# Early loads of x split over two issue queues, and the weight and bias loads moved back

## The edit

ScalarE's queue issues the odd batch of each of the first four pairs, ahead of its other work. SyncE's queue issues their even batches, then both batches of all later pairs. The weights and the bias are issued on SyncE's queue when seven pairs (p = 0 to 6) have been issued, not two.

```diff
+    BY_SCALAR = 4
...
             for p in range(PAIRS):
-                for b in range(2):
+                for b in range(1 if p < BY_SCALAR else 2):
                     if p >= XPAIRS:
                         sp.wait_ge(s_h, 2 * (p - XPAIRS) + 1 + b)
                     sp.dma_start(xin[:, p % XPAIRS, b, :], x[2 * p + b, :, :]).then_inc(s_x[p % XPAIRS][b], 16)
-                if p == 1:
+                if p == BY_SCALAR + 2:
                     sp.dma_start(w_sb[:, :], weight).then_inc(s_weight, 16)
                     sp.dma_start(bias_sb[:, :], bias_col).then_inc(s_weight, 16)
...
         @block.scalar
         def _(act):
+            for p in range(BY_SCALAR):
+                act.dma_start(xin[:, p, 1, :], x[2 * p + 1, :, :]).then_inc(s_x[p][1], 16)
             act.wait_ge(s_const, 2)
             act.activation(dmax[:, 3:4], eps_sb[:, :], ACT.Sqrt)
```

## The computation

```python
def _L0_gnn_ref(x, weight, bias, gumbel):
    xp = jnp.transpose(x, (2, 0, 1))                 # x: (64, 128, 1024) f32
    x_avg = xp.mean(axis=1)
    x_norm = x_avg / jnp.maximum(jnp.linalg.norm(x_avg, axis=-1, keepdims=True), 1e-12)
    sim = (x_norm @ x_norm.T + 1.0) * 0.5
    adj = (sim.reshape(-1) + gumbel[:, 0] > 1.0 - sim.reshape(-1) + gumbel[:, 1]) # as n x n
    ...                                              # graph: W from adj, common neighbours; Wn normalised
    xw = jnp.einsum('nbt,to->nbo', xp, weight)
    out = jnp.einsum('sd,sbt->dbt', Wn, xw) + bias
    return jnp.transpose(out, (1, 2, 0))
h = jnp.maximum(_layernorm(x, axis=-1), 0.0)
x = x + _L0_gnn_ref(h, adj, L0_gnn_bias, L0_gnn_gumbel)
```

## Where the time went without the edit

| | us |
|---|---|
| time, median of 3 (lowest, highest) | 302.03 (302.0, 302.53) |
| profiled execution: its time | 301.36 |
| its span on the slowest core | 299.8 |
| spans of the 8 cores | 297.2 to 299.8 |
| VectorE, TensorE, GpSimd, ScalarE busy | 236.6, 233.7, 184.5, 147.3 |
| chain that ended last: DMA of x, of the span | 25% |

### Its profile

How to read it: one execution, slowest core, us unless ns; L and a number is a source line. 1 busy time by engine, 2 the same in 40 slices (tenths; PEclk the granted TensorE clock), 3 DMA queues, 4 the chain that set the end, 5 groups by cost and what they waited for, 6 DMA issues and landing times.

```text
span 299.8 us, 3982 instructions; the slowest of 8 cores (297.2 to 299.8 us)
## 1 busy us (share of the span) xinstructions
PE 233.7 (78%) x997; PEld 158.0 (53%) x997; DVE 236.6 (79%) x453; ACT 147.3 (49%) x178; POOL 184.5 (62%) x106
## 2 busy tenths in 40 slices
PE   0009798889885589298999458994899999999992
PEld 0004255544541134294565326882687787787882
DVE  1788998889898789627959999699967867867846
ACT  1038789889987595132657770540404214214310
POOL 2018877668766599953104797359296966965651
PEclk9999999999999979759999965699599999999998
DMA  7999999999999999970000000004210323323411
GB/s 187 318 322 333 351 346 295 317 339 355 331 344 284 340 333 286 283 253 0 2 0 3 1 0 2 0 1 101 113 70 35 105 72 105 105 72 105 121 55 70
DMA packets 14277, 50.64 MB, mean 169 GB/s; under 512 B 1712, under 2 KB 2096, under 8 KB 13232
## 3 DMA queue, kind: packets, MB, share of 16 engines
q1 hardware_dynamic: 14256, 50.40, 52.2%
HBM read 46.20 MB, written 4.19 MB: 168 GB/s over the span
## 4 chain that ended last, share of the span: by engine, by line
PE 36%; DMA 25%; DVE 16%; issue 11%; POOL 5%; ACT 4%; SPq 2%; DVEq 0%; ACTq 0%; POOLq 0%
DMA stream<-x 25%; PE ps L1149 25%; POOL node_sums L410 5%; DVE w_low L790 2%; PE ps L1110 2%; PE ps L1061 2%; ACT stream L490 2%; PE ps L1031 2%; DVE node_sums L735 2%; PE ps L998 1%; DVE graph_tmp L777 1%; SPq L354 1%; PE ps L1008 1%; PE ps L1015 1%; DVE xres L777 1%
## 5 line engine op out<-in xcount | busy, mean ns | idle before, releaser
L679 DVE BATCH_NORM_STATS2 stats<-stream 128x6 f32<-128x512 f32 x128 | 84.0, 677 | 18.5 <-DMA stream<-x 17.9
L410 POOL TENSOR_TENSOR node_sums<-node_sums,stream 128x1024 f32<-128x1024 f32 x26 | 61.4, 2361 | 21.3 <-ACT stream L490 19.4
L490 ACT ACTIVATE stream<-stream,shift,rstd 128x1024 f32<-128x1024 f32 (+1 forms) x55 | 64.2, 1217 | 12.3 <-DVE shift L669 10.9
L971 PE MATMUL ps<-stream,ident 128*128 128x512 f32 x112 | 55.3, 623 | 16.9 <-ACT stream L490 16.8
L971 PEld LDWEIGHTS ps<-stream,ident 128*128 128x128 f32 x112 | 19.8, 194 | 47.0 <-issue 46.9
L464 POOL TENSOR_TENSOR total<-total,columns 128x512 f32<-128x512 f32 x15 | 22.7, 1515 | 24.5 <-DVE total L924 24.5
L1149 PE MATMUL ps<-w_diff,h_digits 128*128 128x512 f32 x128 | 34.3, 413 | 3.3 <-DVE h_digits L850 3.3
L1149 PE MATMUL ps<-w_low,h_digits 128*128 128x512 f32 x120 | 30.5, 396 | 1.9 <-DVE w_low L790 1.2
L1149 PE MATMUL ps<-w_high,h_digits 128*128 128x512 f32 x128 | 31.5, 390 | 0.0
L1149 PEld LDWEIGHTS ps<-w_diff,h_digits 128*128 128x128 f32 x128 | 25.5, 201 | 9.5 <-issue 4.1
L971 PE MATMUL ps<-own,ident 128*128 128x512 f32 x16 | 10.2, 798 | 23.0 <-ACT own L490 23.0
(11 more groups left out here) (118 smaller groups left out, 383.5 us busy)
## 6 DMA issues: line engine op xcount, KB each, us to landing
stream<-x SPq DMA_DIRECT2D x64, 512.0 KB, 15.6
stream<-gumbel SPq DMA_DIRECT2D x8, 1024.0 KB, 12.2
xres<-x SPq DMA_DIRECT2D x8, 512.0 KB, 5.1
out<-xres SPq DMA_DIRECT2D x15, 256.0 KB, 2.1
out<-xres SPq DMA_DIRECT2D x2, 128.0 KB, 1.9
w_sb<-weight SPq DMA_DIRECT2D x1, 64.0 KB, 7.5
bias_sb<-bias SPq DMA_DIRECT2D x1, 0.5 KB, 9.1
```

Of the source, the lines that this page charges most:

```text
L410: pool.tensor_tensor(hsum[:, :], hsum[:, :], h_of(p, 0), ALU.add).then_inc(s_pool_sum, 1)
L490: act.activation(h_of(p, b)[:, cols], xin[:, p % XPAIRS, b, cols], ACT.Relu, bias=shift[:, n:n + 1], scale=rstd[:, n:n + 1]).then_inc(s_h, 1)
L679: return dve.bn_stats(stats[:, t % 2, c // 2, 6 * f:6 * f + 6], xin[:, p % XPAIRS, b, half(f)])
L971: return pe.matmul(ps[:, f, :], ident[:, :], h_of(p, 1)[:, half(f)], start=p == 0, stop=True, skip_group_check=True)
```

## On the chip

The edit cost 0.52% of the run time.

| | us |
|---|---|
| after, median of 20 runs (lowest, highest) | 303.15 (300.99, 309.82) |
| before, median of 20 runs beside it | 301.37 (300.56, 317.91) |
| ratio, 95% interval | 1.0052 (1.0028 to 1.0076) |
| profiled execution after, and its span on the slowest core | 304.28, 302.7 |
| spans of its 8 cores | 296.8 to 302.7 |

A forecast was written before the change was run, and what follows sets the result against it. The prediction took transfers of x to bind the kernel up to about 104 us, with spare engine time only at the start. Filling 0.8 us of it gave 302.03 - 0.8 = 301.2 us, range 299.6 to 302.9 us.

The forecast's parts named there:

- the move put at nothing: Behind the seventh pair: the 64.5 KB of weights and bias cost the same engines about as much as in their old place.
- The step from one core to the time: From start to end: a shift of 0.8 us passes to the last x batch, relu, gumbel loads and the kernel's end.
- The second queue fills 0.8 us of the start's shortfall: From 5 to 10 us: the second queue fills a third to a half of the 754 KB (2.1 us) shortfall, 0.8 us.
- the start of the memory itself: From 5 to 10 us: what the second queue leaves of the 2.1 us shortfall is the memory starting up.
- The way to the other side: Interleaved queues delay the first batch, small rows break the full stream: VectorE 1 us later, 303.0 us; slower by over 0.2%: 0.17.
- The stage of x is bound by its loads: Up to about 104 us: transfers of x bind, DMA engines 90% busy or more from 7.5 us, at about 320 GB/s.
- The weights and the bias still came in time: Behind the seventh pair: both loads land well before TensorE wants them at 38.5 us.
- ScalarE's four issues were hidden: At the start: ScalarE's four issues are hidden, as its first real work comes at 14.7 us.

## Looking back

### Why the prediction was wrong

**The outcome.** Forecast was 301.2 us (299.6 to 302.9), faster by over 0.2% with a chance of 0.52 and slower by over 0.2% with one of 0.17. Measured was 303.15 us beside 301.37 us, a ratio of 1.0052 (1.0028 to 1.0076): slower, and just above the range.

**The main cause.** The price is in taking the weights and the bias away from behind the second pair. With that move alone the kernel took 304.66 us where the kernel before took 303.48 us (1.0042, interval 1.0022 to 1.0062), and the mean of the 8 cores rose by 1.23 us. With the split over two queues alone it took 303.33 us against the same 303.48 us (0.9994, 0.9963 to 1.0024). Three kernels left the two loads in their old place and added none: the split alone, VectorE held back alone, and the split begun only when the first batch had landed. Their ratios were 0.9994, 1.0002 and 0.9992, each with 1 in its interval. Wherever neither load stood there, the interval lay above 1: 1.0052 and, measured a second time, 1.006 with the whole change, 1.0042 with the move alone, and 1.0038 (1.0009 to 1.0067) with the loads taken out of the stream of x altogether.

**The step that failed: the move put at nothing.** The prediction had the two loads "cost the same engines about as much" behind the seventh pair as behind the second; alone, the move cost 1.18 us in the medians. In bytes its reason was true: by 100 us the mean core had moved 31,700 KB before and 31,810 KB after. But a batch is usable when the last of its 16 shares is there. In the two profiles of the changed kernel that last share lagged 3.5 us or more behind the middle one on 2 and 3 of the 8 cores at batch 60 of the 64, with the move alone on 6 (up to 6.6 us); in the one profile of the kernel before the lag was 2.6 us at most. Over 72 core traces of nine kernels (all but the two that issued each small load four times) the span goes with the landing of the last share of the last batch (correlation 0.82, 0.90 us of span per us) and much less with the middle share's (0.39); taken within each kernel these are 0.73 and 0.21. A stream at full bandwidth can thus deliver later without moving less. The prediction also left out the issuing: the two small issues held SyncE for 1.61 and 2.95 us on the slowest core of the changed kernel, where they had taken 0.53 and 0.51 us. That this costs time isn't shown; the kernel with both loads out of the stream lost as much without it.

**The step from one core to the time.** I summed along one core. The time is the slowest core's: in the second comparison of the whole change the mean of the cores rose by 0.39 us, and the slowest core's distance from the mean grew from 1.34 to 2.76 us. Most of the measured loss is that distance.

**"The second queue fills 0.8 us of the start's shortfall": wrong.** The whole gain of the sum hung on it: the engines had moved 1071 KB from 5 to 10 us on one core, 754 KB less than at 365 GB/s, and a third to a half of that was to be won. Nothing was: 2082 KB by 10 us before and 2086 KB after in the mean of the cores, and the split alone had the ratio 0.9994 (0.9963 to 1.0024). The shortfall of the first 10 us is therefore not a matter of how many queues feed the engines. This agrees with the Trainium skill, DMA: Bandwidth & Descriptors, section "Issuing engines are not separate DMA queues": loads issued by either engine end up interleaved on the same 16 DMA engines. That the rest of the shortfall is "the start of the memory itself", as the prediction had it, no run tests.

**The way to the other side came near the number by luck.** It named a late first batch with VectorE starting about 1 us later, small rows that break up a full stream, and 303.0 us, a time outside the stated range. The first batch was late, and by more (first statistics at 7.6 us in the mean of the cores, 5.1 us before), but no cost of that shows: with VectorE alone held back to 9.8 us the kernel took 303.2 us against 303.48 us (1.0002, 0.9977 to 1.0027). Its other half, that the small rows break up a stream that ran full, doesn't hold as put: with the move alone the DMA engines' share stayed at 0.97 or more in every window of 4 us from 16 to 104 us, and taking the two loads out of the stream altogether was slower too.

**What held.** The stage of x is bound by its loads. The weights and the bias still came in time (landed at 29.2 us on the slowest core, used from 39.7 us), and ScalarE's four issues were hidden (done at 3.7 us, its first work on a batch at 16.9 us).

**What stays open.** Why the last share lags more when the two small loads are missing from the start. It isn't their rows in the new place that begin it: with the move alone the lag was 1.6 us in the mean of the cores at batch 12, ahead of the small loads (which stand behind batch 13), and grew to 2.2 us at batch 16, 3.0 us at batch 32 and 4.3 us at batch 60, and on the worst core it jumped between batches 9 and 10. In the kernel before it was 1.2 us at batch 12 and 1.7 us at batch 60. The loss without them in the stream (1.16 us in the medians) and with them moved (1.18 us) are alike, but in one the gap between cores grows and in the other all cores are slower, and the intervals are too wide to divide the loss between absence and late place. The move alone and the whole change differ in the same way: the first raised the mean of the cores by 1.23 us, the second by 0.39 us, and whether the split takes part of that back wasn't tested. The lag was read in one execution of each kernel (two of the whole change), which for the move alone was the longest of ten, and it also arose on four cores with the loads in their old place, when VectorE was held back, in the longest execution of twelve. Which of the two loads matters isn't settled either: with the weights alone moved the ratio was 1.0022 (0.9996 to 1.0047). That the lag makes the cores late is a correlation, not an experiment, and with the weights alone moved it all but vanished (0.09 over the 8 cores, last share of the last batch against span).

### What to carry to other kernels

Where a load is split over many DMA engines, look at when its last share lands, not at GB/s: here batch 60 was whole 2.2 us later on the slowest core, though the middle share came as early and the cores had moved as many bytes by 100 us. On several cores, also ask what a change does to the slowest core's distance from the mean, since that alone was over 1 us here. Moving a small load "out of the way" of a stream is a change to be measured like any other. A second issue queue brought nothing here: in the kernel before, SyncE alone had issued 11 batches and the two small loads by 9.4 us, when 2 batches had landed, so issue was not what the loads waited for.

### What the runs showed of the hardware that was not expected

- Small loads in a row are dear by their number: with three more pairs of 64 KB and 0.5 KB the mean core took 4.6 us longer when they stood early, and 4.8 us longer (the move of the first pair included) when they stood late. On the slowest core SyncE needed 0.5 to 0.8 us for each of them early and 0.6 to 4.6 us late, where 12 loads were outstanding (issued less landed) when the first was issued, and the engines' share fell to 0.33 (early) and 0.55 (late) behind them.
- The 16 shares of one load drift apart in a long stream. On the worst core, with the move alone, the last share was 1.4 us behind the middle one at batch 9, 4.8 us at batch 10 and 6.6 us at batch 60, and never less than 3.8 us in between: once behind, it stayed behind.
- With two queues, the first batches of both landed together: VectorE had the first one 2.5 us later than with a single queue (7.6 against 5.1 us in the mean of the cores), and the second only 0.8 us later (8.9 against 8.1 us).
